# Graph attention on one core: half of each adjacency block cast and transposed by DMA

**Profile.** How to read it: one execution, slowest core, us unless ns; L and a number is a source line. 1 busy time by engine, 2 the same in 40 slices (tenths; PEclk the granted TensorE clock), 3 DMA queues, 4 the chain that set the end, 5 groups by cost and what they waited for, 6 DMA issues and landing times.

```text
span 1158.3 us, 42011 instructions
## 1 busy us (share of the span) xinstructions
PE 1119.5 (97%) x18308; PEld 911.0 (79%) x18308; DVE 1055.2 (91%) x1051; ACT 920.5 (79%) x1345; POOL 471.7 (41%) x495
## 2 busy tenths in 40 slices
PE   5989999999999999999999999999999999999993
PEld 4667878777888888888888888888888888888882
DVE  4789999999998999998999899999898999999996
ACT  3668888888888888888888888888888888888881
POOL 1314444446400540071045027045081545485896
PEclk9999999999999999999999999999999999999997
DMA  9037777669888888888888888888888888888851
GB/s 296 2 117 247 247 242 241 224 223 314 274 251 262 252 270 256 256 258 262 259 254 268 254 256 265 259 253 269 253 261 262 261 262 261 262 262 259 267 180 38
DMA packets 147417, 279.74 MB, mean 242 GB/s; under 512 B 5473, under 2 KB 15329, under 8 KB 147233
## 3 DMA queue, kind: packets, MB, share of 16 engines
q1 hardware_dynamic: 145040, 273.43, 77.1%
q0 software_dynamic: 1040, 3.41, 0.8%
q10 hardware_dynamic: 1152, 0.20, 0.1%
HBM read 272.83 MB, written 4.19 MB: 239 GB/s over the span
## 4 chain that ended last, share of the span: by engine, by line
PE 94%; issue 2%; DVE 2%; ACT 0%; POOL 0%; ACTq 0%; DVEq 0%; POOLq 0%
PE pt_ps L629 19%; PE adj_t L596 10%; PE sc L576 10%; PE sc L575 10%; PE sc L579 10%; PE acc_j L603 6%; PE acc_j L604 6%; PE acc_j L602 6%; PE acc_i L603 5%; PE acc_i L604 5%; PE acc_i L602 5%; PE pt_ps L551 1%; PE acc_i L560 1%; PE acc_j L560 0%; DVE f_b L425 0%
## 5 line engine op out<-in xcount | busy, mean ns | idle before, releaser
L425 DVE TENSOR_TENSOR f_b<-f_b 128x1024 f16<-128x1024 f32 x272 | 391.4, 1439 | 0.0
L352 ACT COPY p_t<-pt_ps 128x512 f32<-128x512 f32 x480 | 257.6, 588 | 141.6 <-PE pt_ps L629 141.6
L338 ACT ACTIVATE f_b<-sc 128x512 f32<-128x512 f32 x544 | 325.0, 598 | 36.7 <-PE sc L579 17.8
L432 DVE SCALAR_TENSOR_TENSOR p_i<-adj_t,f_b 128x1024 f32<-128x1024 bf16 x272 | 330.6, 1215 | 11.7 <-DVE f_b L425 8.1
L343 ACT ACTIVATE f_b<-f_b,cols 128x1024 f32<-128x1024 f32 x272 | 313.7, 1153 | 8.9
L443 DVE SCALAR_TENSOR_TENSOR p_j<-ring,f_b 128x1024 f32<-128x1024 f32 x240 | 297.6, 1240 | 0.0
L629 PE MATMUL pt_ps<-ident_f,p_j 128*128 128x128 f32 x1920 | 256.5, 277 | 0.0
L274 POOL TENSOR_TENSOR rden<-acc_s,minus_one 128x4 f32<-128x4 f32 x13 | 14.7, 1133 | 488.6 <-DVE acc_s L459 478.3
L575 PE MATMUL sc<-xt 128*128 128x512 f16 x544 | 206.4, 379 | 1.2 <-DVE xt L398 1.2
L576 PE MATMUL sc<-xt 128*128 128x512 f16 x544 | 206.4, 379 | 0.0
L579 PE MATMUL sc<-xt 128*128 128x512 f16 x544 | 206.3, 379 | 0.0
(11 more groups left out here) (100 smaller groups left out, 1661.5 us busy)
## 6 DMA issues: line engine op xcount, KB each, us to landing
ring<-in_adj_dram SPq DMA_DIRECT2D x256, 1024.0 KB, 5.5
res<-in_x_dram SPq DMA_DIRECT2D x8, 512.0 KB, 7.4
out_dram<-res POOLq DMA_DIRECT2D x13, 256.0 KB, 3.9
out_dram<-res SPq DMA_DIRECT2D x1, 768.0 KB, 4.1
wt<-in_L_gnn_Wt_dram ACTq DMA_DIRECT2D x1, 64.0 KB, 6.2
w<-in_L_gnn_W_dram ACTq DMA_DIRECT2D x2, 32.0 KB, 6.4
b<-in_L_gnn_b_dram ACTq DMA_DIRECT2D x2, 32.0 KB, 6.0
cols<-in_L_gnn_gamma_dram ACTq DMA_DIRECT2D x1, 0.5 KB, 2.9
```

Source lines behind the costliest of these rows:

```text
L338: nc.scalar.activation(f_b[:, u % NF, h * GW:(h + 1) * GW], sc[(2 * u + h) % NSC][:, :], ACT.Tanh, scale=0.5 / (HS * HS)).then_inc(tanh_do ...
L425: tt(f.bitcast(F16)[:, 0::2], f, f.bitcast(BF16)[:, 1::2], ALU.subtract).then_inc(split_done, 1)
L432: stt(out=p_i[:, u % 2, :], in0=adj_t[:, :], scalar=0.0, in1=f_b[:, u % NF, :], op0=ALU.is_gt, op1=ALU.mult).then_inc(masked_i, 1)
```

**Old kernel.**

| | before |
|---|---|
| median of 3 runs | 1160.04 us |
| the profiled execution's own time | 1160.11 us |
| its span, first to last instruction | 1158.3 us |
| PE (TensorE) busy | 1119.5 us, 97% |
| DVE (VectorE) busy | 1055.2 us, 91% |
| ACT (ScalarE) busy | 920.5 us, 79% |
| POOL (GpSimd) busy | 471.7 us, 41% |
| queue of SyncE (q1), share of the 16 DMA engines | 77.1%, 273.43 MB |
| mean granted TensorE clock | 0.989 of full speed |

**Task.**

```python
Hn  = (H - mean(H, 0)) * rsqrt(var(H, 0) + 1e-5) * gamma + beta
Hx  = Hn @ Wt + bt                       # [8192, 128]
e   = sigmoid(Hx @ Hx.T)                 # [8192, 8192]
Am  = where(ceil(A * 0.01) > 0, e, -9e15)
Am[i, i] = 1.0
Aw  = softmax(Am, axis=1)
out1 = leaky_relu(Hn @ W1 + b1)          # [8192, 64]
out2 = leaky_relu(Aw @ (Hn @ W2 + b2))   # [8192, 64]
return layernorm(x + concat([out1, out2], -1))
```

**Modification.** Of each block adj[I, J] the columns 0 to 255 (`PW`) still come in float32 from SyncE's queue and are transposed by TensorE, now all eight 128 x 128 blocks of a visit in one go. The columns 256 to 511 are loaded by GpSimd's queue as bfloat16 (`adj_c`, four buffers, two loads of a visit, 512 rows of 128 columns each). SyncE's queue then transposes them from SBUF to SBUF (`adj_d`, two buffers, one DMA a visit), and the mask of the second unit reads `adj_d` in SBUF instead of `adj_t` in PSUM. The two blocks of a ring slot become separate tiles `ring_i` and `ring_j`. The diagonal of blocks 2 and 3 is set in `adj_c`. GpSimd's finishing of a row is cut into three parts, `sums_part`, `mean_part` and `norm_part`, with the same operations as before, which are placed between the casting loads of later visits.

```diff
+    HB = 2
+    HW = HB * P
+    PW = GW - HW
+    CAST, TURN = 4, 2
+    CASTS, TURNS = 2, 1
...
-        ring = sb("ring", [P, RING, 2, GB, GW], F32)
+        ring_j = sb("ring_j", [P, RING, GB, GW], F32)
+        ring_i = sb("ring_i", [P, RING, GB, PW], F32)
+        adj_c = sb("adj_c", [P, CAST, HB, GB, P], BF16)
+        adj_d = sb("adj_d", [P, TURN, HB, GB, P], BF16)
...
+            def turn(v):
+
+                sp.wait_ge(adj_cast[v % CAST], 16 * CASTS * (v // CAST + 1))
+                if VISITS[v][0] == VISITS[v][1]:
+                    sp.wait_ge(diag_set, GB * (VISITS[v][0] + 1))
+                if v >= TURN:
+                    sp.wait_ge(masked_i, UT * (v - TURN) + UT)
+                sp.dma_start(adj_d[:, v % TURN, :, :, :].rearrange("p h b n -> p (h b) n"),
+                             adj_c[:, v % CAST, :, :, :].rearrange("p h b n -> p (h b n)"), transpose=True
+                             ).then_inc(adj_turned[v % TURN], 16)
+
             for v, (gi, gj) in enumerate(VISITS):
                 s = v % RING
                 if v >= RING:
-                    sp.wait_ge(adjt_ready, UT * (v - RING) + UT)
-                sp.dma_start(ring[:, s, 0, :, :], adj_rows[:, gi * GB:(gi + 1) * GB, gj * GW:(gj + 1) * GW]
-                             ).then_inc(adj_loaded[s][0], 16)
-                if gi == gj:
-                    continue
-                if v >= RING and OFF[UT * (v - RING + 1)]:
-                    sp.wait_ge(masked_j, OFF[UT * (v - RING + 1)])
-                sp.dma_start(ring[:, s, 1, :, :], adj_rows[:, gj * GB:(gj + 1) * GB, gi * GW:(gi + 1) * GW]
-                             ).then_inc(adj_loaded[s][1], 16)
+                    sp.wait_ge(adjt_ready, v - RING + 1)
+                sp.dma_start(ring_i[:, s, :, :], adj_rows[:, gi * GB:(gi + 1) * GB, gj * GW:gj * GW + PW]
+                             ).then_inc(adj_i_loaded[s], 16)
+                if gi != gj:
+                    if v >= RING and OFF[UT * (v - RING + 1)]:
+                        sp.wait_ge(masked_j, OFF[UT * (v - RING + 1)])
+                    sp.dma_start(ring_j[:, s, :, :], adj_rows[:, gj * GB:(gj + 1) * GB, gi * GW:(gi + 1) * GW]
+                                 ).then_inc(adj_j_loaded[s], 16)
+                if v:
+                    turn(v - 1)
+            turn(NV - 1)
...
+            def cast(v):
+
+                gi, gj = VISITS[v]
+                if v >= CAST:
+                    w = v - CAST
+                    pool.wait_ge(adj_turned[w % TURN], 16 * TURNS * (w // TURN + 1))
+                for h in range(HB):
+                    c = gj * GW + PW + h * P
+                    pool.dma_start(adj_c[:, v % CAST, h, :, :], adj_rows[:, gi * GB:(gi + 1) * GB, c:c + P]
+                                   ).then_inc(adj_cast[v % CAST], 16)
...
+            for v in range(CAST):
+                cast(v)
+            set_diagonal(0)
+            set_diagonal(2)
+            for i in range(4):
+                first_half(i)
+            for v in range(CAST, NV):
+                cast(v)
+                if v < ROW1 and v % 2 == 0:
+                    set_diagonal(v)
+                    if v // 2 + 2 < NG:
+                        first_half(v // 2 + 2)
+
+                for i in range(ON_POOL):
+                    if v == min(END[i] + 3, NV - 1):
+                        sums_part(i)
+                    if v == min(END[i] + 4, NV - 1):
+                        mean_part(i)
+                    if v == min(END[i] + 5, NV - 1):
+                        norm_part(i)
...
             def mask_i(u):
+                v, t = divmod(u, UT)
                 dve.wait_ge(split_done, u + 1)
-                dve.wait_ge(adjt_ready, u + 1)
                 if u >= 2:
                     dve.wait_ge(prod_i_done, u - 1)
-                stt(out=p_i[:, u % 2, :], in0=adj_t[:, :], scalar=0.0, in1=f_b[:, u % NF, :],
-                    op0=ALU.is_gt, op1=ALU.mult).then_inc(masked_i, 1)
+                if 2 * t < GB - HB:
+                    dve.wait_ge(adjt_ready, v + 1)
+                    stt(out=p_i[:, u % 2, :], in0=adj_t[:, :], scalar=0.0, in1=f_b[:, u % NF, :],
+                        op0=ALU.is_gt, op1=ALU.mult).then_inc(masked_i, 1)
+                    return
+                if 2 * t == GB - HB:
+                    dve.wait_ge(adj_turned[v % TURN], 16 * TURNS * (v // TURN + 1))
+                h = 2 * t - (GB - HB)
+                stt(out=p_i[:, u % 2, :], in0=adj_d[:, v % TURN, h:h + 2, :, :].rearrange("p h b n -> p (h b n)"),
+                    scalar=0.0, in1=f_b[:, u % NF, :], op0=ALU.is_gt, op1=ALU.mult).then_inc(masked_i, 1)
...
-            def transpose_adj(u):
-                gi, gj, t = groups(u)
-                v = u // UT
-                blk = ring[:, v % RING, 0, :, :]
-                if t == 0:
-                    pe.wait_ge(adj_loaded[v % RING][0], 16 * loads_of(v, 0))
-                    if gi == gj:
-                        pe.wait_ge(diag_set, GB * (gi + 1))
-                if u:
-                    pe.wait_ge(masked_i, u)
-                upper = blk.bitcast(BF16)[:, :, 1::2]
+            def transpose_adj(v):
+                gi, gj = VISITS[v]
+                pe.wait_ge(adj_i_loaded[v % RING], 16 * (v // RING + 1))
+                if gi == gj:
+                    pe.wait_ge(diag_set, GB * (gi + 1))
+                if v:
+                    pe.wait_ge(masked_i, UT * v - 1)
+                upper = ring_i[:, v % RING, :, :].bitcast(BF16)[:, :, 1::2]
                 for h in range(2):
                     for b in range(GB):
                         o = (h * GB + b) * P
-                        c = (2 * t + h) * P
-                        m = nc.tensor.transpose(adj_t[:, o:o + P], upper[:, b, c:c + P], ident_bf[:, :])
+                        m = nc.tensor.transpose(adj_t[:, o:o + P], upper[:, b, h * P:(h + 1) * P], ident_bf[:, :])
                 m.then_inc(adjt_ready, 1)
...
-                if k + 1 < U:
-                    transpose_adj(k + 1)
+                if k + 1 < U and (k + 1) % UT == 0:
+                    transpose_adj((k + 1) // UT)
```

More of the change, by code:

```diff
@@ L146, in gnn_kernel @@
             sem("out1_made"))
-        adj_loaded = [[sem(f"adj_loaded{s}_{h}") for h in range(2)] for s in range(RING)]
+        adj_i_loaded = [sem(f"adj_i_loaded{s}") for s in range(RING)]
+        adj_j_loaded = [sem(f"adj_j_loaded{s}") for s in range(RING)]
+        adj_cast = [sem(f"adj_cast{s}") for s in range(CAST)]
+        adj_turned = [sem(f"adj_turned{s}") for s in range(TURN)]
         scores_ready, tanh_done, exp_done, split_done = (
@@ L167, in gnn_kernel, with loads_j @@
         LAST_STEPS = 6 + 3 * NLB
-        def loads_of(v, h):
-            return sum(w % RING == v % RING and (h == 0 or is_off(UT * w)) for w in range(v + 1))
+        def loads_j(v):
+            return sum(w % RING == v % RING and is_off(UT * w) for w in range(v + 1))
         flush_no = {}
@@ L239, in set_diagonal @@
             def set_diagonal(v):
-                pool.wait_ge(adj_loaded[v % RING][0], 16 * loads_of(v, 0))
+                pool.wait_ge(adj_i_loaded[v % RING], 16 * (v // RING + 1))
+                pool.wait_ge(adj_cast[v % CAST], 16 * CASTS * (v // CAST + 1))
                 for b in range(GB):
-                    blk = ring[:, v % RING, 0, b, b * P:(b + 1) * P]
+                    if b * P < PW:
+                        blk = ring_i[:, v % RING, b, b * P:(b + 1) * P]
+                    else:
+                        blk = adj_c[:, v % CAST, b - PW // P, b, :]
                     nc.gpsimd.affine_select(out=blk, in_=blk, compare_op=ALU.not_equal, fill=1.0, base=0,
                                             pattern=[[-1, P]], channel_multiplier=1).then_inc(diag_set, 1)
[L247 to L254, removed]
+            def cast(v):
[7 more added lines that the diff above has]
+                                   ).then_inc(adj_cast[v % CAST], 16)
             def bc(v, w):
@@ L266, in row_sums, with sums_part @@
                 return n
[L268 to L271, removed]
+            EPI = 6 + 7 + 3 + 7 + 3
+            def sums_part(i):
+                n = EPI * i
+                lower = res[:, i * GB:(i + 1) * GB, DH:D]
                 acc = acc_s[:, i * GB:(i + 1) * GB, :]
@@ L283, in _, with mean_part @@
                 tt(lower, lower, att[:, :, :], ALU.add).then_inc(epi_step, 1)
-                pool.wait_ge(epi_step, n + 6)
-                n = row_sums(rows, cent, n + 6)
+            def mean_part(i):
+                rows = res[:, i * GB:(i + 1) * GB, :]
+                pool.wait_ge(epi_step, EPI * i + 6)
+                n = row_sums(rows, cent, EPI * i + 6)
                 ts(mean[:, :], cent[:, :, 0], 1.0 / D, None, ALU.mult).then_inc(epi_step, 1)
@@ L290, in _, with norm_part @@
                 tt(sq[:, :, :], cent[:, :, :], cent[:, :, :], ALU.mult).then_inc(epi_step, 1)
-                pool.wait_ge(epi_step, n + 3)
```

(16 more changed lines are left out.)

**Effect.** New time over old: 1.131, so slower.

The changed kernel takes 1314.74 us (median of 4 runs, 1306.07 to 1329.75) against 1160.07 us before (1158.93 to 1160.46): ratio 1.131, 95% interval 1.125 to 1.137. The ratios and intervals here leave out runs that took over 1.5% longer than the fastest of their kernel, as the longest here did; the medians have them in (without it, 1312.32 us). The span of the profiled execution is 1315.4 us, 157.1 us more than before.

The account below looks back on a forecast made before the run. TensorE was taken to bound the kernel where the change acts, with VectorE nearly full. 1160 us less 58 us of transposes plus 10 us of handoff waits gave 1112 us, range 1090 to 1200, new DMA work hidden.

Parts of the forecast that it names:

- the new DMA work hides: On the DMA queues: a visit's loads take 6.1 us, leaving 1.5 us for transposing, all hidden behind the 7.61 us visit.
- The removal: On TensorE: half of the transposes into adj_t go, 1088 x 53 ns = 58 us, about 0.43 us a visit.
- the 10 us forecast for handoffs: With TensorE and VectorE both nearly full: small handoff waits, some 0.07 us a visit or 10 us.
- its limit as was said: On VectorE: busy for 7.5 us of an off-diagonal visit, just below the 7.61 us TensorE would need.
- The step that failed first: On GpSimd: it has to issue 272 casting loads, like its stores of res, which land 3.9 us after issue.
- the term for the casting loads: On the DMA queues: the cast half of the i block takes at most 1.75 us a visit.
- the 1.5 us left for them: On the DMA queues: 1.5 us a visit remains for transposing 0.26 MB; by the skill's 261 GB/s it takes 1.0 us.
- The rival that was named: On the DMA queues: transposes at a third of 300 GB/s take 2.6 us, queues 8.7 us a visit, 1270 us; slower 0.30.

**Why the prediction was wrong.**

It was forecast that TensorE gives back 58 us, that some 10 us are lost in handoffs, that the new DMA work hides, and that the kernel ends at 1112 us. It took 1314.74 us, 1.131 times the 1160.07 us before.

**The main cause: VectorE's second mask of a visit waits, 156 us in all, for transposes whose casting loads GpSimd issues late, because it finishes rows first. The second cause: the DMA queues are too full for the pace of the visits.** Both parts were shown. Where neither acts (no row finishing on GpSimd and no loads of adj[J, I]) the 105 off-diagonal visits of the second stage take 817 us. With the finishing alone they take 971 us, with the full traffic alone 931 us, with both, as in the changed kernel, 994 us. Before the change they took 862 us. In the changed kernel the first cause weighs more: with the loads of adj[J, I] left out alone the kernel took 1286.47 us, 28 us less, and the mask waited 151 us all the same; with the finishing left out alone it took 1245.09 us, 70 us less.

**The removal was sized right.** Taking 8 transposes from TensorE was said to make a visit 0.43 us shorter. With the finishing and the loads of adj[J, I] left out the visits went from 8.21 to 7.78 us, TensorE busy for 799 of 800 us, so next to nothing of the 10 us forecast for handoffs. VectorE, busy for 53.6 of 55 us in a stretch without waits, is as near its limit as was said. With the casting loads and the row finishing taken away, the kernel took 1112.3 us. That it is the predicted 1112 us to a tenth of a percent is chance, since this kernel does less; but the gain is there, where what pays for it is left out.

**The step that failed first: GpSimd was only counted, not put in order.** The prediction named the 272 casting loads that it must issue and went on to the queues. What matters is what they stand behind. GpSimd takes its instructions one after the other, and now a row's finishing lies between the casts: at row 1, 17.4 us of waiting for the flush of the row (the time at which VectorE has added the row's sums), then three parts of which the middle one took 19.5 us. The finishing itself also grew, from 27.7 to 35.3 us of GpSimd a row (the last section says with what). In 60 us it issued the casts of three visits, where seven or eight visits should pass. Where neither the finishing nor the loads of adj[J, I] were there, a cast was issued 41 us ahead of its mask (median of the 105 visits); in the changed kernel nothing of this lead was left behind most rows: a mask started 7 to 9 us after its cast was issued, once the cast had landed and the transpose was done. Hence pairs of visits of up to 16 us, and 156 us of waiting by VectorE. With the same instructions and transfers, but the three parts moved two or more visits further back for the first ten rows, the kernel took 1214.07 us, 101 us less. The page before had shown the material:

```profile
L274 POOL TENSOR_TENSOR rden<-acc_s,minus_one 128x4 f32<-128x4 f32 x13 | 14.7, 1133 | 488.6 <-DVE acc_s L459 478.3
```

That is the first instruction of a row's finishing on GpSimd, which then ran in one piece. It waited 478 us in total for VectorE's flushes without harm, since in the second stage nothing stood behind it that another engine waited for.

**The step that failed second: the term for the casting loads.** The prediction let all transfers hide within 7.6 us a visit, and priced the casting loads like the plain 512-byte rows of x, at 1.75 us. Their packets took 41 ns at the median, also where the queues had room (41 ns without the loads of adj[J, I]), against 29 ns for those of x. That makes 2.62 us on 16 engines. The transposes, for which there was no row, took 1.15 us by their packets' median of 18 ns, and 1.77 us by their mean of 27.6 ns where neither the finishing nor the loads of adj[J, I] were there, so they were about at the 1.5 us left for them. In all, by medians, an estimate of 7.93 us, and a visit at TensorE's pace has 7.8. With the finishing left out, so that most casts were issued in time, the visits took 8.87 us and the kernel 1245.09 us. Leaving out the transposes, or the casting loads, or the loads of adj[J, I] as well brought them to 7.8 or 7.9 us each time. What the full queues held up there was mostly not the data: VectorE waited only 34 us for the transposes, while TensorE stood idle for 80 us in gaps that no semaphore ends (the last section shows them). In the changed kernel itself such gaps are only 12 us between 300 and 1130 us.

The Trainium skill (DMA: Bandwidth & Descriptors, Latency and other measured facts) gives a DMA transpose 261 GB/s. Here 256 B in 18 ns on 16 engines is 228 GB/s at the median, and the mean of 34 ns in the full queues is 119 GB/s; the measurement decides.

**The rival that was named was the wrong one.** It had the transposes at 2.6 us a visit, the queues at 8.7 us, and 1270 us in the end. With the finishing left out the visits did take 8.87 us, but by the sum of all transfers: leaving out the casting loads or the loads of adj[J, I] cured that as well as leaving out the transposes. The closeness of 8.7 and 8.87 us is luck, and the queues alone do not reach the measured time. The chance of 0.30 for slower was too low, and the upper bound of 1200 us left no room for two causes at once.

**Smaller terms.** The first 30 visits, every second one on the diagonal, lost 23 us (202.4 to 225.2 us). There GpSimd sets the diagonal in a block that has first to be cast, and waited 56 us for those casts; with the finishing and the casting loads left out the stretch took 191.8 us. That this wait is what makes the stretch longer was not tested by itself. The granted TensorE clock is 0.936 on average where it was 0.989: around one of the long waits, in which TensorE stood idle for 7.1 us, it was at half, the lower of its two levels, for 6.8 us. In all it was there for 169 us, against 39 us with the finishing and the loads of adj[J, I] left out, where it was 1.00 from 300 to 1100 us. TensorE's busy time for the same 17,220 matmuls is 1123.5 us, against 1067.5 us there, so an estimate of the clock's part is up to 56 of the 188 us between these two executions; most of the rest is the 116 us that TensorE waits for the second mask.

**What stays open.** The costs of the two parts overlap (153 and 114 us alone, 177 together). That a stall gives the queues time to catch up fits this (DMA share 0.36 as one begins), and so do the visits of 7.8 us between the pairs, but no run isolates it. It is open too why the kernel with the finishing placed later, at 1214.07 us, is faster than the one without any finishing, at 1245.09 us: the gaps that no semaphore ends are fewer there, 44.5 us in place of 80.1, and nothing shows why.

**What to carry to other kernels.**

Before work is given to an engine with time to spare, write down its instruction order and ask for each new item what stands ahead of it and for whom that waits: an idle share of 59% says nothing of the longest stretch in which the engine can't answer. A load that feeds a short buffer chain must not stand behind a wait for a later stage. And add up the queues' packets by kind with their own times: here a sum as large as the bounding engine's time was already too much.

**What the runs showed of the hardware that was not expected.**

**Full DMA queues let TensorE run dry of instructions.** In the kernel without row finishing TensorE has 74 gaps, 80 us in all, between 300 and 1130 us that no semaphore ends; the kernel before has none there. With the casting loads left out too there are 16, of 6.8 us in all, with the transposes left out too one. From the chain in order of time of the first (start, us):

```profile
610.30 1.82 issue
...
619.42 1.12 issue
...
628.24 0.95 issue
...
636.98 0.65 issue
```

They come every 8 to 9 us, as do the 16,384-byte packets of the queue that the page calls q8 instruction. All 74 gaps end 2.2 to 3.3 us after the start of such a packet, which itself takes about 1 us. Counted in TensorE's own instructions, from each gap to the next there are 256 or a multiple of 256, give or take one, and the 11 gaps of the changed kernel lie on the same grid of 256. The packet for the first gap above starts between 609.7 and 609.8 us (60.1% of 16 engines in 0.1 us, so one engine for 0.96 us):

```profile
q8 instruction: 1, 0.02, 60.1%
```

The Trainium skill (Runtime: NRT & Kernel Launch, Instruction fetch mechanics) has an engine's instructions refilled in blocks of 16 KiB, 256 instructions. The count agrees: 136 packets for 34,440 matmuls and weight loads, 253 each, and 145 for 36,616 before. The same section calls the cost mostly hidden; in the full queues it was 80 us, and with adj[J, I] left out too it was none. That the gaps wait for these packets is read from their times and places; no run moved the instruction traffic alone.

**GpSimd's own work got slower, and the times point to VectorE's new mask, not to the casting loads.** The 26 instructions that finish a row took 35.3 us of GpSimd in place of 27.7 us before the change. Of the 338 for all 13 rows, 40 took 4.7 to 5.8 us, where none took 4 us before. Within each of these 40, and of none of the other 298, lies a whole second mask of VectorE, the one that now reads `adj_d` in SBUF instead of `adj_t` in PSUM. One of them, with VectorE's instructions beside it (start, us):

```profile
857.30 5.61 POOL L311 TENSOR_SCALAR att<-att 128x256 f32<-128x256 f32 x1
...
857.02 1.43 DVE L486 TENSOR_TENSOR f_b<-f_b 128x1024 f16<-128x1024 f32 x1
858.35 1.21 DVE L501 SCALAR_TENSOR_TENSOR p_i<-adj_d,f_b 128x1024 f32<-128x1024 bf16 x1
859.48 1.21 DVE L512 SCALAR_TENSOR_TENSOR p_j<-ring_j,f_b 128x1024 f32<-128x1024 f32 x1
860.61 1.40 DVE L486 TENSOR_TENSOR f_b<-f_b 128x1024 f16<-128x1024 f32 x1
861.88 1.23 DVE L495 SCALAR_TENSOR_TENSOR p_i<-adj_t,f_b 128x1024 f32<-128x1024 bf16 x1
```

GpSimd's instruction ends at 862.9 us, during the next mask that reads PSUM. The nearness to a cast does not decide: the first sum of the third part, right behind a cast, took 1066 ns on average, 1866 ns before. That VectorE holds GpSimd up here is read from these times and not shown by a run: none changed the mask's source alone.
